# A sandwich block on one core: one load queue, early transposes, ffn low halves on GpSimd, x1 kept in PSUM and another end

**Trace summary.** One profiled execution on the slowest core, in us unless ns is written; L12 is line 12 of the kernel. 1 busy time (PEld: TensorE's weight loads), 2 busy tenths in 40 slices (PEclk: granted clock), 3 DMA queues, 4 the chain that ended last, 5 costly groups with the idle time before them and its releaser, 6 DMA issues.

```text
span 399.6 us, 5751 instructions
## 1 busy us (share of the span) xinstructions
PE 357.6 (89%) x1690; PEld 285.3 (71%) x1690; DVE 337.4 (84%) x961; ACT 305.5 (76%) x530; POOL 135.2 (34%) x205
## 2 busy tenths in 40 slices
PE   0869869999999989999999989999999989998980
PEld 0647658687778667888778868888888868776760
DVE  3797898898999998989998899879696998987641
ACT  3698959898767895796998669978799568777761
POOL 3830123640173226402841165105620561050202
PEclk9987989999999999999999999999999999999996
DMA  7832000000000000000000000100000000000001
GB/s 241 248 93 71 27 0 0 3 0 2 1 2 0 0 28 1 1 2 0 27 2 0 2 1 0 28 0 3 27 0 2 0 28 2 0 28 0 0 26 30
DMA packets 8112, 9.25 MB, mean 23 GB/s; under 512 B 528, under 2 KB 5776, under 8 KB 8080
## 3 DMA queue, kind: packets, MB, share of 16 engines
q1 hardware_dynamic: 7792, 8.65, 7.1%
q10 hardware_dynamic: 288, 0.21, 0.2%
HBM read 6.77 MB, written 2.10 MB: 22 GB/s over the span
## 4 chain that ended last, share of the span: by engine, by line
PE 48%; DVE 28%; ACT 10%; issue 7%; POOL 4%; DMA 2%; SPq 1%; POOLq 0%; DVEq 0%; ACTq 0%
PE bank L1085 5%; PE bank L1084 5%; PE bank L1071 5%; PE bank L1069 4%; PE bank L992 3%; DVE h_hidden_lo L638 3%; PE bank L977 3%; PE bank L973 3%; PE bank L928 3%; PE bank L974 3%; PE bank L989 3%; PE bank L990 3%; DVE X L794 2%; PE bank L1052 2%; PE bank L1055 2%
## 5 line engine op out<-in xcount | busy, mean ns | idle before, releaser
L446 ACT ACTIVATE h_hidden_hi<-bank,cols 128x512 fp32r<-128x512 f32 x64 | 42.5, 706 | 16.3 <-PE bank L977 15.9
L638 DVE TENSOR_TENSOR ffn_gate_lo<-bank,ffn_gate_hi 128x512 fp32r<-128x512 f32 x64 | 42.4, 681 | 9.1 <-ACT bank L516 8.8
L638 DVE TENSOR_TENSOR h_hidden_lo<-bank,h_hidden_hi 128x512 fp32r<-128x512 f32 x64 | 41.8, 676 | 5.2 <-ACT bank L451 5.2
L516 ACT ACTIVATE bank<-bank,cols 128x512 f32<-128x512 f32 x64 | 41.8, 671 | 1.0
L451 ACT ACTIVATE bank<-bank,cols 128x512 f32<-128x512 f32 x64 | 41.4, 686 | 0.4
L1069 PE MATMUL bank<-ffn_gate_hi,ffn_w_hi 128*128 128x512 f32 x96 | 39.1, 407 | 0.0
L1071 PE MATMUL bank<-ffn_gate_lo,ffn_w_hi 128*128 128x512 f32 x96 | 38.1, 397 | 0.8 <-DVE ffn_gate_lo L638 0.7
L318 POOL TENSOR_TENSOR N<-X,ln_x_mv 128x512 f32<-128x512 f32 x8 | 10.0, 1246 | 70.6 <-DVE X L778 70.6
L992 PE MATMUL bank<-h_hidden_lo,attn_w_hi 128*128 128x512 f32 x64 | 27.3, 426 | 6.5 <-DVE h_hidden_lo L638 6.5
L510 ACT ACTIVATE ffn_gate_hi<-bank,cols 128x512 fp32r<-128x512 f32 x32 | 21.9, 694 | 13.0 <-PE bank L1071 8.6
L510 ACT ACTIVATE ffn_h_hi<-bank,cols 128x512 fp32r<-128x512 f32 x32 | 21.7, 705 | 10.4 <-PE bank L1071 9.7
(11 more groups left out here) (146 smaller groups left out, 1121.9 us busy)
## 6 DMA issues: line engine op xcount, KB each, us to landing
raw<-ffn_w SPq DMA_DIRECT2D x5, 512.0 KB, 3.6
out<-X SPq DMA_DIRECT2D x8, 256.0 KB, 2.3
raw<-attn_w SPq DMA_DIRECT2D x6, 256.0 KB, 6.6
X<-x SPq DMA_DIRECT2D x2, 256.0 KB, 6.0
raw<-ffn_w SPq DMA_DIRECT2D x1, 256.0 KB, 2.6
bc<-rows ACTq DMA_DIRECT2D x1, 192.0 KB, 5.2
cols<-columns ACTq DMA_DIRECT2D x1, 16.5 KB, 6.0
X<-x SPq DMA_DIRECT2D x1, 0.5 KB, 11.2
```

The costliest lines, as they stand in the source:

```text
L446: nc.scalar.activation(dst, bank(f"{L}u{j}", c)[:, :], ACT.Gelu, bias=bias_of(L, j)).then_inc(*hi[L].done(c, j))
L516: nc.scalar.activation(u[:, :], u[:, :], ACT.Gelu, scale=cols[:, C_HS[L] + j:C_HS[L] + j + 1]).then_inc(*act2[L].done(c, j))
L638: return nc.vector.tensor_tensor(dst, whole, high.bitcast(f32), ALU.subtract)
```

**Starting point.**

| what | before |
|---|---|
| median of 3 runs | 401.74 us (400.99 to 401.85) |
| profiled execution: its time, its span | 401.44 us, 399.6 us |
| PE busy | 357.6 us (89%), 1690 matmuls |
| PEld busy | 285.3 us (71%) |
| DVE busy | 337.4 us (84%) |
| ACT busy | 305.5 us (76%) |
| POOL busy | 135.2 us (34%) |
| mean granted TensorE clock | 0.979 |
| chain that ended last | PE 48%, DVE 28%, ACT 10%, issue 7%, POOL 4%, DMA 2% |

**Task.**

```python
def attn(x):                         # _ln: layer norm with gain ln_g and bias ln_b
    n = _ln(x)
    W1 = gelu(n @ h1_w1 + h1_b1) @ h1_w2 + h1_b2
    W2 = gelu(n @ h2_w1 + h2_b1) @ h2_w2 + h2_b2
    W3 = tril(einsum('bzn,bsn->bzs', W1, W2))
    t = _ln(gelu(einsum('bzs,bsm->bzm', W3, n)))
    x1 = x + t
    return x + gelu(_ln(x1) @ fm_w1 + fm_b1) @ fm_w2 + fm_b2
def ffn(x):                          # the weights are -1, 0 or 1, with a scale per output
    h = silu(tlin(x, w1_w, w1_s)) * tlin(x, w2_w, w2_s)
    h = gelu(tlin(h, h1_w, h1_s))
    h = gelu(tlin(h, h2_w, h2_s))
    return tlin(h, w3_w, w3_s)
x = x + layernorm(attn(layernorm(x)))
x = x + layernorm(ffn(layernorm(x)))
```

**Change tried.**

- Loads: `rows` and `columns` go through SyncE's queue instead of ScalarE's; x comes in four pieces instead of three, in another order among the weight pieces.
- TensorE: 44 transposes of the identity are issued first, into the bank that `nT` of chunk 0 then takes. `n_transpose(0)` and two up products go ahead of `fm_bias_product`, which has one more product.
- The low halves of the ffn weights (`ffn_w_lo`, 6 steps) move from VectorE to GpSimd, in 11 steps of 512 columns.
- The GpSimd passes on normalised x go from four a chunk (`n0_centre`, `n0_scale`, `n0_b`, `n0_b2`) to two (`xr_scale`, `xr_b`), since a shift by a constant per token drops out in the layer norm that follows; fm_b2 is added in `fm_evict`.
- x1 stays in the PSUM bank of `t` until `m_norm`, and the branch sum in that of `oT` until `x_branch`; both were in the SBUF tile X1. `FREED` follows: `t` from `t_g` to `m`, `oT` from `o_sum` to `xo`.
- The end of the last chunk: the eviction of w3 is halved, `f_centre` and `f_end` on VectorE and `x_shift` on GpSimd replace `f_normalise` and `x_end`, and the store goes in two halves.
- `TURNS` and the order of steps on every engine are new throughout, and `lo_count` comes later.

```diff
-        FREED = {"nT": (nT_lo, 0), "mT": (mT_lo, 0), "oT": (o_sum, 0), "h1d": (hT_lo["h1"], 0), "h2d": (hT_lo["h2"], 0),
-                 "fmd": (fm_out, 0), "s0": (s_lo, 0), "s1": (s_lo, 1), "t": (t_g, 0), "yT": (yT_lo, 0), "w3": (w3_out, 0),
+        FREED = {"nT": (nT_lo, 0), "mT": (mT_lo, 0), "oT": (xo, 0), "h1d": (hT_lo["h1"], 0), "h2d": (hT_lo["h2"], 0),
+                 "fmd": (fm_out, 0), "s0": (s_lo, 0), "s1": (s_lo, 1), "t": (m, 0), "yT": (yT_lo, 0), "w3": (w3_out, 0),
...
+            x_piece(0, 0, 1)
+            sp.dma_start(bc[:, :, :], rows.rearrange("(o r) d -> o r d", o=1).broadcast_to([P, 3, D])).then_inc(rows_in, 16)
+            attn_piece(0)
+            attn_piece(1)
+            attn_piece(2)
+            sp.dma_start(cols[:, :], columns).then_inc(cols_in, 16)
+            x_piece(1, 1, 2)
+            for i in (3, 4, 5):
                 attn_piece(i)
+            x_piece(2, 2, 3)
+            for i in (0, 1):
+                sp.wait_ge(*attn_lo.at(0, 2 * i + 1))
+                ffn_piece(i)
+            x_piece(3, 3, CHUNKS)
...
+            def xr_scale(c):
...
+                nc.gpsimd.tensor_tensor(XR[:, :, :], xc(c), per_token(LN["x"]["r"]), ALU.mult).then_inc(*xr.done(c, 0))
...
+                nc.gpsimd.tensor_tensor(XRB[:, :, :], XR[:, :, :], row(R_B), ALU.add).then_inc(*xr.done(c, 1))
...
+            def x_shift():
+                pool.wait_ge(*o_shifted.at(LAST, 1))
+                pool.wait_ge(*y.at(LAST))
+                nc.gpsimd.tensor_tensor(xc(LAST), xc(LAST), per_token(o_shift[LAST % RING]), ALU.add).then_inc(*last_shifted.done(0))
+
+            def ffn_w_lo_p(i, k):
+                c0, _, at = F_PIECES[i]
+                pool.wait_ge(*ffn_hi.at(0, i))
+                w = slice(c0 + k * DI, c0 + (k + 1) * DI)
+                nc.gpsimd.tensor_tensor(Fw[1][:, w], raw[:, at + k * DI:at + (k + 1) * DI], Fw[0][:, w].bitcast(f32),
+                                        ALU.subtract).then_inc(*ffn_lo.done(0, F_LO_BEFORE[i] + k))
...
-            def ffn_w_lo(i):
-                c0, c1, at = F_PIECES[i]
-                dve.wait_ge(*ffn_hi.at(0, i))
-                low(Fw[1][:, c0:c1], raw[:, at:at + c1 - c0], Fw[0][:, c0:c1]).then_inc(*ffn_lo.done(0, i))
...
-                nc.vector.tensor_tensor(flat(X1[:, :, :]), bank("oT", c)[:, :], flat(N0[:, :, :]), ALU.add).then_inc(*o_sum.done(c))
+                nc.vector.tensor_tensor(bank("oT", c)[:, :], bank("oT", c)[:, :], flat(XR[:, :, :]), ALU.add).then_inc(*o_sum.done(c))
...
+            def f_centre():
+                dve.wait_ge(*f_stats.at(LAST, 1))
+                if LAST:
+                    dve.wait_ge(*x_out.at(LAST - 1))
+                for t in range(T):
+                    last = nc.vector.tensor_scalar(FN[:, t, :], bank("fT", LAST)[:, t * P:(t + 1) * P], mv("f")[:, t, 0:1], None, ALU.subtract)
+                last.then_inc(*last_centred.done(0))
+
+            def f_end():
+                dve.wait_ge(*last_shifted.at(0))
+                dve.wait_ge(*f_rstd.at(LAST, 1))
+                dve.wait_ge(*last_centred.at(0))
+                for t in range(T):
+                    xt = X[:, LAST * T + t, :]
+                    last = nc.vector.scalar_tensor_tensor(xt, FN[:, t, :], LN["f"]["r"][:, t:t + 1], xt, ALU.mult, ALU.add)
+                    if t % 2:
+                        last.then_inc(*last_out.done(0, t // 2))
...
+            for _ in range(44):
+
+                nc.tensor.transpose(bank("nT", 0)[:, 0:P], ident[:, :], ident[:, :])
+            n_transpose(0); up_mm("h1", 0, 0); up_mm("h1", 1, 0); fm_bias_product(); up_mm("h1", 2, 0); up_mm("h2", 0, 0)
```

More of the change, by code:

```diff
@@ L69, in sandwich_block @@
     FP = len(F_PIECES)
+    F_LO_BEFORE = [sum((c1 - c0) // DI for c0, c1, _ in F_PIECES[:i]) for i in range(FP + 1)]
     C_B1 = {"h1": 0, "h2": J, "fm": 2 * J}
@@ L140, in bank @@
             return place[f"{group}.{c}"]
-        x_in = [sem(f"x_in{k}") for k in range(3)]
+        x_in = [sem(f"x_in{k}") for k in range(4)]
         attn_in, ffn_in = [sem(f"attn_in{i}") for i in range(6)], [sem(f"ffn_in{i}") for i in range(FP)]
@@ L245, in _ @@
+            x_piece(3, 3, CHUNKS)
+            sp.wait_ge(*attn_lo.at(0, 5))
+            sp.wait_ge(*fm_b.at(0))
+            ffn_piece(2)
+            for i in (3, 4, 5):
+                sp.wait_ge(*ffn_abs.at(0, i - 3))
+                ffn_piece(i)
+            for c in range(LAST):
                 sp.wait_ge(*x_out.at(c))
                 sp.dma_start(ov[:, c * T:(c + 1) * T, :], xc(c)).then_inc(stored, 16)
-            sp.wait_ge(stored, 16 * CHUNKS)
+            for k in (0, 1):
+                half = slice(LAST * T + 2 * k, LAST * T + 2 * k + 2)
+                sp.wait_ge(*last_out.at(0, k))
+                sp.dma_start(ov[:, half, :], X[:, half, :]).then_inc(stored, 16)
@@ L329, in n0_b @@
                     pool.wait_ge(rows_in, 16)
[L330 to L335, removed]
+                pool.wait_ge(*xr.at(c, 0))
+                nc.gpsimd.tensor_tensor(XRB[:, :, :], XR[:, :, :], row(R_B), ALU.add).then_inc(*xr.done(c, 1))
             def t_r(c):
@@ L358, in f_r @@
             def f_r(c):
-                ln = LN["f"]
                 if c:
@@ L362, in f_r @@
                 rstd(f_rstd, "f", f_stats, c)
+                if c == LAST:
+                    return
                 pool.wait_ge(*f_rstd.at(c, 1))
-                nc.gpsimd.tensor_tensor(f_mr[:, :], mv("f")[:, :, 0], ln["r"][:, :], ALU.mult).then_inc(*f_rstd.done(c, 2))
+                nc.gpsimd.tensor_tensor(f_mr[:, :], mv("f")[:, :, 0], LN["f"]["r"][:, :], ALU.mult).then_inc(*f_rstd.done(c, 2))
                 pool.wait_ge(*f_rstd.at(c, 2))
@@ L479, in fm_evict @@
                 act.wait_ge(*down["fm"].at(c, J - 1))
-                nc.scalar.activation(OTA[:, :], bank("fmd", c)[:, :], ACT.Copy).then_inc(*fm_out.done(c))
+                nc.scalar.activation(OTA[:, :], bank("fmd", c)[:, :], ACT.Identity, bias=fm_b2[:, :]).then_inc(*fm_out.done(c))
             def yT_high(c):
@@ L522, in w3_evict, with w3_evict_half @@
                 nc.scalar.activation(OTF, bank("w3", c)[:, :], ACT.Copy, scale=cols[:, C_S3:C_S3 + 1]).then_inc(*w3_out.done(c))
+            def w3_evict_half(k):
+                act.wait_ge(*fT.at(LAST - 1))
+                act.wait_ge(*w3.at(LAST))
+                half = slice(2 * k * P, 2 * (k + 1) * P)
+                nc.scalar.activation(OTF[:, half], bank("w3", LAST)[:, half], ACT.Copy, scale=cols[:, C_S3:C_S3 + 1]).then_inc(*last_evicted.done(0, k))
             def f_normalise(c):
@@ L749, in x1_sum @@
                 for t in range(T):
-                    last = nc.vector.scalar_tensor_tensor(X1[:, t, :], X1[:, t, :], LN["t"]["r"][:, t:t + 1], N0B1[:, t, :], ALU.mult, ALU.add)
+                    tile = columns_of(bank("t", c))(t)
+                    last = nc.vector.scalar_tensor_tensor(tile, tile, LN["t"]["r"][:, t:t + 1], XRB[:, t, :], ALU.mult, ALU.add)
                 last.then_inc(*x1.done(c))
@@ L754, in x1_st @@
                 dve.wait_ge(*x1.at(c))
-                stats(x1_stats, tile_of(X1), LN["x1"]["st"], c)
+                stats(x1_stats, columns_of(bank("t", c)), LN["x1"]["st"], c)
             def x1_ag(c):
@@ L767, in m_norm @@
             def m_norm(c):
+                if c:
+                    dve.wait_ge(*mT_.at(c - 1))
                 dve.wait_ge(*x1_rstd.at(c, 1))
-                normalise(m, tile_of(X1), tile_of(X1), "x1", c)
+                normalise(m, tile_of(M), columns_of(bank("t", c)), "x1", c)
             def mT_low(c):
@@ new lines, in _ @@
+            down_lo("h2", 1); mT_low(0); score_mask(0, 1); n_first(2); score_lo(0, 1); score_mask(1, 1); up_lo("fm", 0, 0)
+            score_lo(1, 1); up_lo("fm", 1, 0); n_second(2); up_lo("fm", 2, 0); up_lo("fm", 3, 0); t_st(1); nT_low(2); t_ag(1)
+            t_gain(1); n_first(3); up_lo("h1", 0, 2); lo_test(); n_second(3); lo_raise(); up_lo("h1", 1, 2); up_lo("h1", 2, 2)
+            up_lo("h1", 3, 2); branch(0); o_st(0); up_lo("h2", 0, 2); up_lo("h2", 1, 2); o_ag(0); x1_sum(1); down_lo("h1", 2)
@@ new lines, in _ @@
+            gate_lo(1, 0); gate_2(2, 0); gate_2(3, 0); gate_lo(2, 0); branch(1); gate_lo(3, 0); o_st(1); t_st(2); o_ag(1)
+            t_ag(2); n_first(4); t_gain(2); layer_lo("a", 0, 0); layer_lo("a", 1, 0); layer_lo("a", 2, 0); x_branch(1)
+            layer_lo("a", 3, 0); y_st(1); x1_sum(2); y_ag(1); x1_st(2); layer_lo("b", 0, 0); x1_ag(2); y_norm(1)
+            layer_lo("b", 1, 0); m_norm(2); layer_lo("b", 2, 0); yT_low(1); layer_lo("b", 3, 0); mT_low(2); up_lo("h2", 2, 3)
+            n_second(4); up_lo("h2", 3, 3); gate_1(0, 1); up_lo("fm", 0, 2); gate_2(0, 1); down_lo("h2", 3); gate_1(1, 1)
@@ new lines, in _ @@
+            x_ag(6); gate_2(1, 1); score_mask(0, 3); up_lo("fm", 1, 2); gate_lo(0, 1); gate_lo(1, 1); score_mask(1, 3)
+            score_lo(0, 3); f_st(0); score_lo(1, 3); f_ag(0); up_lo("fm", 2, 2); gate_1(2, 1); x_st(7); gate_1(3, 1)
```

(94 more changed lines are left out.)

546 lines of the change are left out of this document (207 added, 339 removed), and 40 rows, old and new, of the table TURNS.

**After the run.** The kernel now needs 4.4% less time.

The changed kernel takes 384.47 us (median of 4 runs, 381.51 to 385.68) against 401.80 us (400.99 to 402.33): a ratio of 0.956, with a 95% interval of 0.9503 to 0.9616. It is 17.3 us faster, and the predicted 391.0 us with its range of 386 to 396 us was too slow. The profiled execution of after is the slowest of its four, 1.2 us above their median.

The account below looks back on a forecast made before the run. The prediction took TensorE to bound the kernel through its middle, with the gain mainly at both ends. Its terms, 3.5 + 4 + 2.3 + 1 = 10.8 us off 401.74 us, gave 391.0 us, range 386 to 396 us.

Parts of the forecast that it names:

- The middle: Between 120 and 200 us: TensorE bounds the kernel, busy 76.09 of 80 us, so little idle time can return; 1 us.
- The GpSimd passes: In the middle: fewer GpSimd passes beside VectorE's give back part of TensorE's few idle microseconds, 1 us.
- the mechanism that was named: In the middle: the gain of 1 us comes from fewer GpSimd passes running beside VectorE's.
- Holding banks longer: Eight chunks: two banks held longer make TensorE wait about 1.5 us in each, giving 404 us; chance of slower 0.09.
- The opening: Start to 40 us: earlier, faster first products (3.5 us), and relief of VectorE with waits and clock (4 us).
- the start: First layer product: 2 us for starting earlier and 1.5 us for first products at full clock, 3.5 us.
- VectorE's relief and the clock: From 20 to 40 us: ffn low halves moved to GpSimd relieve waits and the 0.76 granted clock, 4 us.
- The end: Last steps: one VectorE pass of about 1.4 us replaces ScalarE's normalisation, GpSimd's sum and two small steps; 2.3 us.

**Why the prediction was right or wrong.**

The direction was right; the size, 10.8 us, was too small (17.3 us measured), and its parts were placed wrongly. The main cause of the gain is the new order of steps and banks: it makes up 8.4 us of it.

- **The middle, sized at 1 us: the step that failed.** The prediction said that TensorE bounds the middle, that a new issue order can give back only part of its few idle microseconds there, and put 1 us down to fewer GpSimd passes beside VectorE's. Measured at equal TensorE work, the stretch from 20% to 60% went from 146.98 to 135.89 us, 11.1 us, and all from 20% to the last product gave 13.1 of the 15.6 us by which the span fell. Two mistakes are in it. The idle time of one stretch of 80 us (3.9 us) was read, and not extended over the rest of the middle. And busy time hides pauses: records of 0.39 us start 0.23 us apart, so the stretch showed 6.5 us of idle time, while its 13 pauses of over 0.2 us alone were 8.6 us.
- **The main cause is the new order of steps and banks.** With the order of before put back (values in SBUF, ffn low halves on VectorE) the kernel took 397.35 us; with the new order and the values still in SBUF, 388.97 us. The 8.4 us between them is the largest single part, and 6.3 us of it lie between 20% and 60% of the work (143.5 to 137.2 us). Up to about 1.5 us of the 8.4 may belong to the ffn low halves, which alone took the kernel from 384.47 to 385.99 us, a difference not resolved. In the trace the new order ends the waits of TensorE for low halves that stood behind less urgent or held steps in VectorE's list. That VectorE was nearly full there (138.99 of 146.98 us) is not the main reason: with its busy time cut by 16.1 us, the old order gained only 2.7 us.
- **The GpSimd passes, all of the 1 us: mis-sized too.** With the old order kept, and the load queue, the early transposes, the fewer GpSimd passes and the new end in place, the stretch from 20% to 60% was 3.5 us shorter (147.0 to 143.5 us). Loads, early transposes and the end do not fall into it. Single VectorE passes are held while GpSimd works beside them (at the worst 1.45 us instead of 0.34 us); in that stretch this cost VectorE 6.5 us before, 3.4 us in this kernel and nothing in the changed one. So the mechanism that was named fits what is seen, and it may be worth most of the 3.5 us. That is argued and not shown: no run took the GpSimd passes away alone, and x1 and the branch sum had a tile each instead of one together.
- **Holding banks longer, the named way to a slower kernel, went the other way.** The prediction's rival had TensorE wait for two banks held longer, about 1.5 us in each chunk. With x1 and the branch sum moved back to SBUF and the banks freed early, the kernel took 388.97 us instead of 384.47 us, so keeping them in PSUM gains 4.5 us (4.1 us by the ratios). VectorE passes with two SBUF inputs can be held when GpSimd works beside them (2.88 us for four, against 1.12 us with one input in PSUM), and with the new order TensorE shows no wait at all between 100 and 250 us, so none for a bank.
- **The opening, sized at 7.5 us (3.5 us for the start, 4 us for VectorE's relief and the clock): mis-sized.** The first layer product did start 3.6 us earlier, at 10.85 us instead of 14.42 us. Much of that came from the load of x, which landed at 3.57 instead of 6.32 us and which the prediction didn't name. At 3% of the work TensorE was 4.0 us ahead, a slow stretch behind the early transposes (a granted 0.59 from 10 to 20 us) already counted, and at 20% only 0.7 us (1.6 us with products counted by their spacing). The lead was lost to a granted clock of 0.83 from 40 to 60 us instead of 0.91 and to waits for VectorE, 3.8 us at once near 47 us. The low halves on GpSimd gained about 1.5 us (385.99 us without), and the early transposes about 2 us (386.42 us without them), neither of them resolved. With the old order, early transposes and load queue included, TensorE was no earlier at 20% of the work than before (103.0 against 101.6 us).
- **The end, sized at 2.3 us: right, and a little large.** From the last product for w3 to the end of the span it took 11.06 us before (388.54 to 399.60) and 9.22 us after (374.78 to 384.00), 1.8 us less. The parts are as forecast: ScalarE's 1.51 us and GpSimd's 1.26 us, with two small steps ahead of them, gave way to one VectorE pass of 1.14 us.
- **The sum.** By the times, the load queue, early transposes, fewer GpSimd passes and new end bring 5.4 us (402.72 to 397.35 us), the order with the ffn low halves 8.4 us and the placement 4.5 us. That is 18.3 us and not 17.3, because the kernel before took 402.72 us beside these runs and 401.80 us beside the changed kernel. The forecast had all of its 10.8 us in the opening, the end and the 1 us of GpSimd passes, nothing for the order in the middle, and the placement only as a cost.

The long wait in the opening of the changed kernel, in its timeline:

```profile
47.57 0.80 PE L1013 MATMUL bank<-h_hidden_lo,attn_w_hi 128*128 128x512 f32 x1 [3.76 <-DVE h_hidden_lo L637]
```

The end of the changed kernel, in its timeline:

```profile
378.15 1.13 DVE L840 TENSOR_SCALAR raw<-bank,ln_f_mv 128x128 f32<-128x128 f32 x4
378.59 1.03 POOL L301 TENSOR_TENSOR ln_f_r<-ln_f_ve,neg_half 128x4 f32<-128x4 f32 x1
379.71 1.14 DVE L849 SCALAR_TENSOR_TENSOR X<-raw,ln_f_r,X 128x128 f32<-128x128 f32 x4 [0.43 <-POOL ln_f_r L301]
380.35 1.75 SPq L267 DMA_DIRECT2D out<-X  x2
```

The centring runs beside GpSimd's reciprocal root, and the first half of the store is issued before the last pass has ended (380.85 us).

What stays open: which of the moved steps carry the 8.4 us, how much of it is the place of the steps and how much that fewer VectorE passes meet a GpSimd pass, and how much of the 4.5 us for the placement is held passes. The stretches of the work are each read from a single profiled execution.

**What to carry to other kernels.**

A nearly full engine is not a full one: before calling a stretch bound, compare two kernels at equal work, or the starts of consecutive matmuls, since overlapping records hide short pauses. When one engine prepares operands for another from a fixed list, the place of each step in the list can be worth more than the work in it; here 16 us less busy time of VectorE gained 2.7 us, and another order 8.4 us. Look for single passes of VectorE that take several times their median, and at what GpSimd does beside them. An early lead in the opening counts only if it is still there where the steady part begins.

**What the runs showed of the hardware.**

- A VectorE pass of 128x128 with both inputs in SBUF, about 345 ns in the median, took up to 1443 ns (the sum of x and the normalised branch, before) or 1346 ns (x1 sum, values in SBUF) beside a 128x512 pass of GpSimd. With one input in PSUM the longest of these two steps were 351 and 358 ns. Normalisations with a single input were held as well where it was in SBUF: up to 1450 ns in the kernel before, beside a GpSimd pass of 1.30 us.
- The two products that the early transposes made fast were bought with 6.5 us of TensorE work, and a pause of 1.19 us later the records were at 0.63 us again.
- The first products before the change have records of 0.63 us while the stretch from 10 to 20 us shows a granted clock of 1.00; without the early transposes it is the same. So here the column alone doesn't show the slow start, and the records and their spacing do.
